# A pre-norm scan-and-MLP layer on 8 cores: the instruction order of all five engines made anew

**Profile.** How to read it: one execution, slowest core, us unless ns; L and a number is a source line. 1 busy time by engine, 2 the same in 40 slices (tenths; PEclk the granted TensorE clock), 3 DMA queues, 4 the chain that set the end, 5 groups by cost and what they waited for, 6 DMA issues and landing times.

```text
span 261.0 us, 3637 instructions; the slowest of 8 cores (257.4 to 261.0 us)
## 1 busy us (share of the span) xinstructions
PE 218.0 (84%) x1056; PEld 100.9 (39%) x1056; DVE 201.8 (77%) x334; ACT 170.9 (65%) x251; POOL 32.9 (13%) x59
## 2 busy tenths in 40 slices
PE   0047979999939872499999999999999999999983
PEld 0033434444324421245444444444444444443331
DVE  0488598599967893978999999798999889872143
ACT  2182389632169998879958589859577774457731
POOL 2434001000000000000000031223432110011100
PEclk9999999999979998589999999999999999999999
DMA  5799999999950593004845239322894954334364
GB/s 74 257 163 247 237 166 171 277 233 216 287 97 1 166 241 79 0 0 171 215 101 208 115 100 279 64 45 40 257 308 121 222 141 131 154 161 80 115 209 161
DMA packets 28810, 41.19 MB, mean 158 GB/s; under 512 B 22387, under 2 KB 22387, under 8 KB 26614
## 3 DMA queue, kind: packets, MB, share of 16 engines
q1 hardware_dynamic: 25376, 24.13, 31.8%
q0 software_dynamic: 3120, 16.78, 29.3%
q10 hardware_dynamic: 294, 0.05, 0.1%
HBM read 35.70 MB, written 8.39 MB: 169 GB/s over the span
## 4 chain that ended last, share of the span: by engine, by line
PE 52%; ACT 17%; DVE 13%; issue 11%; DMA 4%; ACTq 0%; DVEq 0%; SPq 0%
PE ps L484 17%; PE ps L421 13%; PE ps L449 11%; PE ps L464 9%; ACT xnT L619 3%; DMA xs<-x 3%; DVE bn L877 2%; DVE bn L878 2%; PE ps L479 2%; ACT xn L611 2%; ACT sq L635 2%; ACT xn L599 2%; ACT xn L609 2%; PE ps L407 2%; DVE tmp L959 1%
## 5 line engine op out<-in xcount | busy, mean ns | idle before, releaser
L421 PE MATMUL ps<-xnT,ws 128*128 128x512 bf16 x256 | 62.3, 402 | 3.7 <-ACT xnT L619 3.7
L484 PE MATMUL ps<-w,xnT 128*128 128x512 bf16 x256 | 57.9, 379 | 2.3 <-DMA xnT<-w 2.3
L421 PEld LDWEIGHTS ps<-xnT,ws 128*128 128x128 bf16 x256 | 25.9, 103 | 36.9 <-issue 11.4
L407 PE MATMUL ps<-ident_sb,xn 128*128 128x128 bf16 x128 | 11.8, 252 | 31.9 <-ACT xn L599 25.1
L484 PEld LDWEIGHTS ps<-w,xnT 128*128 128x128 bf16 x256 | 24.9, 98 | 32.9 <-issue 3.2
L435 PE MATMUL ps<-w,w 128*128 128x512 bf16 x128 | 29.6, 388 | 0.8 <-ACT xnT L619 0.8
L464 PE MATMUL ps<-wpb,hT 128*128 128x512 bf16 x128 | 29.9, 379 | 0.0
L449 PE MATMUL ps<-w,w 128*128 128x512 bf16 x128 | 28.8, 379 | 0.0
L631 ACT ACTIVATE ab<-ps 128x1024 f32<-128x1024 f32 x16 | 16.3, 1021 | 16.8 <-PE ps L421 16.8
L360 POOL TENSOR_SCALAR ve<-ss 128x1 f32<-128x1 f32 x16 | 7.7, 479 | 126.6 <-ACT xn L673 83.2
L407 PEld LDWEIGHTS ps<-ident_sb,xn 128*128 128x128 bf16 x128 | 9.7, 113 | 35.8 <-issue 34.4
(11 more groups left out here) (90 smaller groups left out, 305.7 us busy)
## 6 DMA issues: line engine op xcount, KB each, us to landing
w<-w_ffn POOLq DMA_DIRECT2D x8, 512.0 KB, 24.1
xs<-x POOLq DMA_DIRECT2D x2, 2048.0 KB, 34.4
xs<-x SPq DMA_DIRECT2D x2, 2048.0 KB, 9.0
y<-xs SPq DMA_DIRECT2D x8, 512.0 KB, 3.2
xs<-x SPq DMA_DIRECT2D x4, 512.0 KB, 9.7
ws<-w_scan POOLq DMA_DIRECT2D x4, 512.0 KB, 13.3
xs<-x POOLq DMA_DIRECT2D x2, 1024.0 KB, 16.3
w<-w_ffn1t POOLq DMA_DIRECT2D x2, 1024.0 KB, 30.5
```

The costliest lines, as they stand in the source:

```text
L407: mm = e.transpose(out[:, 128 * g:128 * (g + 1)], xn1[:, jt, 128 * g:128 * (g + 1)], ident[:, :])
L421: mm = e.matmul(pair("m", q, h, ep)[:, 512 * e2:512 * (e2 + 1)], ws[:, job, e2, g, :], xnT[:, q % 2, g, :], start=(g == 0), stop=(g == 7))
L484: mm = e.matmul(pair("f", q, jt)[:, 512 * c:512 * (c + 1)], xnT[:, q % 2, g, 128 * jt:128 * (jt + 1)], w123[:, g, 512 * c:512 * (c + 1)], ...
```

**Starting point.**

| what | before |
|---|---|
| median of 3 runs (lowest, highest) | 261.86 us (261.17, 278.79) |
| the profiled execution's own time | 262.68 us |
| its span, slowest of 8 cores | 261.0 us (others from 257.4) |
| TensorE busy | 218.0 us, 84% |
| VectorE busy | 201.8 us, 77% |
| ScalarE busy | 170.9 us, 65% |
| the chain that ended last | PE 52%, ACT 17%, DVE 13%, issue 11%, DMA 4% |

**Computes.**

```python
def rms_norm(x): return x * rsqrt(mean(square(x)) + EPS_RMS)
def attn(x, W_m, v_vec, W_proj, out_scale):     # x: (8, 2048, 1024), k = 256
    xn = rms_norm(x)
    M = (xn @ W_m.T).reshape(B, T, k, 2, 2)
    norms = sqrt(sum(square(M), axis=(-2, -1), keepdims=True))
    M = M / maximum(norms, 1e-06)
    S = parallel_prefix_matmul(M)               # S[t] = M[t] @ ... @ M[0], each 2 x 2
    h = matmul(S, v_vec[None, None]).reshape(B, T, k * 2)
    return x + out_scale * (h @ W_proj.T)
def ffn(x, weight, aux_weight1, aux_weight2, bias):
    h = x @ weight @ aux_weight1 @ aux_weight2
    return tanh(h + bias)
x = x + attn(layernorm(x), ...)
x = x + ffn(layernorm(x), ...)
```

**Patch.** No operation is added or removed. The lists of all five engines are in another order, and `pe_order` follows TensorE's (its hunk and SyncE's are left out here). On GpSimd's queue the third x (`load_first(2)`) is issued ahead of the last scan weight, and the fourth (`load_first(3)`) ahead of three quarters of w2. Three semaphores (norms, roots, scaled matrices) become one per half. Seven of the eight `scale_wp` steps move ahead, and most of the output additions of VectorE move behind the fourth scan.

```diff
@@ -169,7 +169,9 @@
         var_ready, lnr_ready, ln_ready = sem("var_ready"), sem("lnr_ready"), sem("ln_ready")
         xn01_ready = [[sem(f"xn{q}_ready{jt}") for jt in range(4)] for q in range(2)]
         xn_ready = sem("xn_ready")
-        n2_ready, inv_ready, normed = sem("n2_ready"), sem("inv_ready"), sem("normed")
+        n2_ready = [sem(f"n2_ready{h}") for h in range(2)]
+        inv_ready = [sem(f"inv_ready{h}") for h in range(2)]
+        normed = [sem(f"normed{h}") for h in range(2)]
         s1_ready, cast_done, scan_done = sem("s1_ready"), sem("cast_done"), sem("scan_done")
         sq2_ready, r2_ready, xn2_ready = sem("sq2_ready"), sem("r2_ready"), sem("xn2_ready")
         v2_ready = sem("v2_ready")
...
             def load_w1(i):
@@ -364,28 +381,41 @@
                                 OP.pow).then_inc(r2_ready, 1)
-            e.wait_ge(x_in[0][0], 16)
             load_ws(0)
             load_ws(1)
             load_first(1, 0)
+            load_first(1, 1)
             load_ws(2)
-            load_first(1, 1)
+            load_first(2)
             load_ws(3)
             load_w1(0)
+            load_w2(0)
             load_w1(1)
-            load_w2(0)
-            load_first(2)
-            for i in (1, 2, 3):
-                load_w2(i)
             load_first(3)
+            load_w2(1)
+            load_w2(2)
+            load_w2(3)
             load_w3(0)
-            for i in (1, 2, 3):
-                load_w3(i)
-            for n in range(6):
-                rstd2(n)
+            load_w3(1)
+            load_w3(2)
+            load_w3(3)
+            rstd2(0)
+            rstd2(1)
+            rstd2(2)
+            rstd2(3)
+            rstd2(4)
+            rstd2(5)
             load_last()
-            for n in range(6, 16):
-                rstd2(n)
+            rstd2(6)
+            rstd2(7)
+            rstd2(8)
+            rstd2(9)
+            rstd2(10)
+            rstd2(11)
+            rstd2(12)
+            rstd2(13)
+            rstd2(14)
+            rstd2(15)
         def tensor_program(e):
...
@@ tensor_program @@
             scan_in(1, 1, 0)
+            scan_in(1, 1, 1)
+            turn(2, 0)
+            turn(2, 1)
             fold1(0)
-            scan_in(1, 1, 1)
             fold1(1)
             fold1(2)
             fold1(3)
-            turn(2, 0)
+            turn(2, 2)
             fold1(4)
-            turn(2, 1)
+            turn(2, 3)
             fold1(5)
-            turn(2, 2)
             fold1(6)
-            turn(2, 3)
             fold1(7)
             scan_in(2, 0, 0)
+            scan_in(2, 0, 1)
+            scan_in(2, 1, 0)
+            scan_in(2, 1, 1)
+            fold2(0)
             turn(3, 0)
-            scan_in(2, 0, 1)
+            fold2(1)
             turn(3, 1)
-            scan_in(2, 1, 0)
+            fold2(2)
             turn(3, 2)
-            scan_in(2, 1, 1)
             turn(3, 3)
-            fold2(0)
-            fold2(1)
+            fold2(3)
             scan_in(3, 0, 0)
-            fold2(2)
             scan_in(3, 0, 1)
-            fold2(3)
             scan_in(3, 1, 0)
+            fold2(4)
+            scan_in(3, 1, 1)
             proj(0, 0)
-            scan_in(3, 1, 1)
             proj(0, 1)
-            fold2(4)
             proj(0, 2)
+            proj(0, 3)
+            proj(1, 0)
+            proj(1, 1)
             fold2(5)
-            proj(0, 3)
             fold2(6)
-            proj(1, 0)
             fold2(7)
-            proj(1, 1)
+            proj(1, 2)
+            proj(1, 3)
             ffn(0, 0)
-            proj(1, 2)
             ffn(0, 1)
-            proj(1, 3)
             ffn(0, 2)
+            ffn(0, 3)
+            ffn(1, 0)
             proj(2, 0)
-            ffn(0, 3)
             proj(2, 1)
-            ffn(1, 0)
             proj(2, 2)
+            proj(2, 3)
             ffn(1, 1)
-            proj(2, 3)
             ffn(1, 2)
             ffn(1, 3)
-            for jt in (0, 1, 2):
-                ffn(2, jt)
-            for jt in (0, 1, 2):
-                proj(3, jt)
+            ffn(2, 0)
+            ffn(2, 1)
+            proj(3, 0)
+            proj(3, 1)
+            proj(3, 2)
+            proj(3, 3)
+            ffn(2, 2)
             ffn(2, 3)
-            proj(3, 3)
-            for jt in range(4):
-                ffn(3, jt)
+            ffn(3, 0)
+            ffn(3, 1)
+            ffn(3, 2)
+            ffn(3, 3)
...
@@ scalar_program @@
                 e.activation(ab[:, q % 2, 2 * ep:2 * ep + 2, :, h, :],
                              src[:, :].rearrange("p (e a u) -> p e a u", e=2, a=2), AF.Copy)
                 if q >= 1:
-                    e.wait_ge(normed, 2 * (q - 1) + h + 1)
+                    e.wait_ge(normed[h], q)
                 e.activation(sq[:, h, 2 * ep:2 * ep + 2, :],
                              src[:, :].rearrange("p (e t) -> p e t", e=2),
                              AF.Square).then_inc(sem_free("m", q, h, ep), 1)
             def inverse(q, h):
-                e.wait_ge(n2_ready, 2 * q + h + 1)
+                e.wait_ge(n2_ready[h], q + 1)
                 step(e.activation(sq[:, h, 1, :], sq[:, h, 0, :], AF.Ln))
                 e.activation(sq[:, h, 0, :], sq[:, h, 1, :], AF.Exp,
-                             scale=-0.5).then_inc(inv_ready, 1)
+                             scale=-0.5).then_inc(inv_ready[h], 1)
             def cast(q):
@@ -698,7 +734,9 @@
                                      AF.Tanh).then_inc(half_read, 1)
                     return
                 wait_full(e, "f", q, jt)
-                if n >= NBT:
+                if n < NBT:
+                    e.wait_ge(normed[n // 2], NQ)
+                else:
                     e.wait_ge(y_ready, n - NBT + 1)
                 e.activation(bt[:, n % NBT, :], pair("f", q, jt)[:, :],
                              AF.Tanh).then_inc(sem_free("f", q, jt), 1)
...
-            m_out(0, 1, 0)
             turned_out(1, 2)
             turned_out(1, 3)
+            m_out(0, 1, 0)
             m_out(0, 1, 1)
+            rstd(2, 0, 4)
+            inverse(0, 1)
             m_out(1, 0, 0)
-            inverse(0, 1)
             m_out(1, 0, 1)
             m_out(1, 1, 0)
-            inverse(1, 0)
+            apply1(2, 0)
+            apply1(2, 1)
+            m_out(1, 1, 1)
+            apply1(2, 2)
+            turned_out(2, 0)
+            apply1(2, 3)
+            stats_act(3, 0)
+            turned_out(2, 1)
             fold1_out(0)
-            rstd(2, 0, 4)
-            apply1(2, 0)
-            m_out(1, 1, 1)
             fold1_out(1)
             inverse(1, 1)
-            apply1(2, 1)
+            inverse(1, 0)
+            turned_out(2, 2)
             fold1_out(2)
-            apply1(2, 2)
-            turned_out(2, 0)
             fold1_out(3)
-            apply1(2, 3)
-            turned_out(2, 1)
-            stats_act(3, 0)
+            turned_out(2, 3)
             fold1_out(4)
-            turned_out(2, 2)
             stats_act(3, 1)
+            scale_wp(0)
             fold1_out(5)
-            turned_out(2, 3)
             stats_act(3, 2)
+            stats_act(3, 3)
+            scale_wp(1)
+            scale_wp(2)
             fold1_out(6)
+            fold1_out(7)
+            m_out(2, 0, 0)
+            m_out(2, 0, 1)
+            rstd(3, 0, 4)
+            apply1(3, 0)
             cast(0)
-            stats_act(3, 3)
-            rstd(3, 0, 4)
-            fold1_out(7)
-            apply1(3, 0)
+            m_out(2, 1, 0)
+            m_out(2, 1, 1)
             apply1(3, 1)
-            m_out(2, 0, 0)
+            apply1(3, 2)
+            scale_wp(3)
+            scale_wp(4)
             turned_out(3, 0)
-            apply1(3, 2)
-            m_out(2, 0, 1)
+            fold2_out(0)
+            apply1(3, 3)
+            inverse(2, 1)
             turned_out(3, 1)
-            apply1(3, 3)
-            m_out(2, 1, 0)
+            scale_wp(5)
+            scale_wp(6)
+            turned_out(3, 2)
+            turned_out(3, 3)
+            fold2_out(1)
+            fold2_out(2)
             inverse(2, 0)
-            turned_out(3, 2)
-            scale_wp(0)
-            m_out(2, 1, 1)
-            scale_wp(1)
-            turned_out(3, 3)
-            fold2_out(0)
-            scale_wp(2)
-            scale_wp(3)
-            inverse(2, 1)
-            scale_wp(4)
-            fold2_out(1)
-            for i in (5, 6, 7):
-                scale_wp(i)
-            fold2_out(2)
+            scale_wp(7)
+            fold2_out(3)
             m_out(3, 0, 0)
+            m_out(3, 0, 1)
             cast(1)
-            m_out(3, 0, 1)
-            fold2_out(3)
             m_out(3, 1, 0)
-            inverse(3, 0)
+            m_out(3, 1, 1)
+            fold2_out(4)
...
@@ vector_program @@
                 e.wait_ge(v_step, done["n2", q, h])
                 e.scalar_tensor_tensor(s[:, 0, :], s[:, 0, :], 1e-19, s[:, 1, :],
```

(285 more changed lines are left out.)

100 lines of the change are left out of this document (35 added, 65 removed), and 22 rows, old and new, of the table order.

**Predicted.** TensorE was taken as the limit where the change acts, with the scan having to keep up. From 261.9 us, 17 for holes and slow matmuls and 2 near the end came off, 4 for new holes went on: 247 us, range 239 to 257.

**Effect.** Change in run time: -5.4%.

| what | before | after |
|---|---|---|
| median of the runs | 261.88 us (4 runs) | 247.56 us (247.05 to 247.82, 4 runs) |
| ratio to before, 95% interval | 1 | 0.946 [0.9431, 0.9488] |
| span of the profiled execution, slowest core | 261.0 us | 246.3 us |
| TensorE busy | 218.0 us, 84% | 213.7 us, 87% |
| VectorE busy | 201.8 us, 77% | 201.8 us, 82% |

The change made the kernel 5.4% faster. Executions in the chip's slower state, such as the one of 278.79 us among the four of before, are left out of every ratio.

What follows compares the result with a forecast made beforehand.

Steps and rivals of the forecast that it cites:

- 17 us of holes and slow matmuls: TensorE, third and fourth x: holes of 4.67, 1.95 and 8.32 us plus 2.1 us slow matmuls close, up to 17 us.
- their statistics and scaling come earlier, so their transposes find their input: VectorE and ScalarE, third and fourth x: earlier loads and normalization let TensorE's transposes find input, closing the 17 us.
- the scan must keep up, and additions go behind it: VectorE: most output additions move behind the fourth scan, so the fourth projection starts well before 227.6 us.
- 2 us for a hole near the end: TensorE near the end: the 1.68 us hole should close too, counted as 2 us won.
- 4 us set aside for new holes: About 4 us given back: a ScalarE root waiting for VectorE ahead of second-fold drains, and later weights.
- The way to no gain: First fold: w1 and w2 land late, a 10 us or longer hole, about 262 us; chance within 2%: 0.11.

**Why the prediction came true, and where its steps did not.**

The forecast was 247 us, in a range of 239 to 257; measured were 247.56 us, 0.946 [0.9431, 0.9488] of before. The direction and the place were right. Several terms were not, and they cancelled: that the figure was met to 0.6 us is luck.

**The main cause.** In the kernel before, the chain that ended last stays on TensorE from 108 to 229 us, and TensorE came late to that stretch because it had waited for the third and the fourth normalized x. The change closed these holes. Counted on TensorE from its first scan job: to the first scan job of the third quarter it needed 74.2 us before (21.94 to 96.14) and 64.06 after (26.51 to 90.57). From there to the point where all scan jobs and five blocks of the second fold are done, it needed 57.8 us before (50.9 us to 147.0 us, and 6.9 us for one scan job and one fold block, which stood later in the list) and 47.2 us after (to 137.78). That is 10.1 and 10.6 us, 20.7 in all. From there to the end of its last block both needed 102.6 to 102.7 us. The first scan job comes 4.6 us later, which leaves 16.2 us at TensorE's last block, and the end behind that block grew from 4.4 to 5.9 us, where the last two stores take 4.3 us (median) to land instead of 2.5: 14.7 us of span. The prediction had added up 17 us won on these holes, 2 us won near the end and 4 us given back; measured were 20.7 us, nothing, and 4.6 and 1.5 us lost at the two ends that had no term.

**The step "17 us of holes and slow matmuls" was mis-sized a little.** It named three holes of 4.67, 1.95 and 8.32 us and 2.1 us of a slow scan block. The same stretch gave 20.7 us, although 2.3 us of waits stand in it in the kernel after (1.02, 0.53, 0.41 and 0.37 us). Smaller holes went too (0.78 us, and 2.5 us between the first two quarters' jobs), and more slow matmuls, such as the fold block behind the 4.67 us hole (4.57 us instead of 3.62). The slow scan block was a matter of the granted clock: in the kernel before its mean is 0.64 from 108 to 115 us, right behind the 8.32 us in which TensorE did nothing, and in the kernel after it is 1.00 from 90 to 112 us (busy time per stretch):

```profile
108.00:115.00 7.00, 6.92 (x33) 3.44 (x34) 6.27 (x14) 5.20 (x6) 0.00 (x0) 0.64 0.00 0
```

```profile
90.00:112.00 22.00, 22.00 (x113) 10.30 (x112) 19.95 (x40) 20.66 (x31) 0.53 (x1) 1.00 0.17 25
```

The columns are the stretch and its length, then busy us and instructions of PE, PEld, DVE, ACT and POOL, the granted clock, the DMA share and GB/s. Taken by single microseconds, the clock of before is 0.50 (1.2 GHz, the lower of its two levels) from 108 to 113 us and 1.00 (2.4 GHz) from 114 us on. The Trainium skill, "TensorE: Matmul & The Clock Gate" (Part 1: The HAM clock gate), says that the low level is the default and that activity releases it; the two rows agree with that.

**The step "their statistics and scaling come earlier, so their transposes find their input" held for the third x and failed for the fourth.** The step says that the third and the fourth x are loaded and normalized earlier. For the third x it needs both halves of the change. With the new load order alone, all other lists as before, the kernel took 264.1 us, and the holes stayed; with the third x's statistics and scaling earlier as well it took 256.9 us, and the 4.7 us hole was gone. (The prediction put all three holes on the path that ended last. That chain runs over VectorE and ScalarE from 39 to 108 us, so only the last hole can be read from it; the 7.2 us between these two runs show that the first one counted as well.) With all of the change but the load order it took 263.0 us, since VectorE stood 14.55 us for the third x. In the old queue the third x was issued at 19.96 us behind the weights of the first fold and needed 36.2 us to land; issued at 24.66 us ahead of them it needs 11.2 us. The Trainium skill, "DMA: Bandwidth & Descriptors" (Two DMAs through the same engine are not ordered), says that within one queue of one engine descriptors start in order; the two landing times agree.

The fourth x is hardly earlier against TensorE. ScalarE's timelines, the end of its statistics and its first scaling, before and after:

```profile
103.67 0.20 ACT L613 ACTIVATE mv<-ssx 128x1 f32<-128x1 f32 x1
...
106.70 2.37 ACT L599 ACTIVATE xn<-xs,bxn,lnr 128x1024 bf16<-128x1024 f32 x2 [0.97 <-DVE bxn L899]
```

```profile
93.34 0.20 ACT L649 ACTIVATE mv<-ssx 128x1 f32<-128x1 f32 x1
...
101.26 1.24 ACT L635 ACTIVATE xn<-xs,bxn,lnr 128x1024 bf16<-128x1024 f32 x1 [0.42 <-DVE bxn L944]
```

The statistics end 10.3 us earlier, but the scaling starts only 5.4 us earlier, since ScalarE's new list puts weight scalings and the drains of two fold blocks and two scan jobs between them; and TensorE begins the third quarter's scan jobs 5.6 us earlier as well. With the third x early but TensorE's old order the hole was 8.33 us, as before. What closed it in the kernel after is TensorE's own list: three more scan jobs and a fold block stand ahead of the transpose. With that transpose alone put back by three blocks the kernel took 254.2 us, 0.9673 of before, and the hole measured 5.01 us. So this part is worth some 5.6 us (0.9673 less 0.946, times 262), and the prediction gave it to the earlier statistics. Whether a scaling right behind the statistics would have closed the hole as well was not run.

**The step "the scan must keep up, and additions go behind it" was right, and binding.** With four output additions of 1.2 us each put back ahead of the fourth scan's last step, the kernel took 253.1 us instead of 247.6. In the kernel after, TensorE begins the fourth projection without a wait, 0.65 us after the scan's result; with the additions ahead it stood 4.16 us for it. VectorE and TensorE arrive there together. This fits the chain that ended last, which from 33 to 194 us runs over VectorE and ScalarE in the kernel after, though TensorE is 98% busy from 94 to 209 us.

**The sum had no term for the start of the kernel.** Three bias steps now stand ahead of VectorE's first statistics, which begin at 13.79 us instead of 9.57. VectorE's timeline of the kernel after shows it standing for the bias rows first:

```profile
10.86 0.78 DVE L1105 CAST bias<-brow 128x1024 bf16<-128x1024 f32 x1 [10.86 <-DMA brow<-bias_row]
11.74 1.22 DVE L1109 TENSOR_TENSOR brow<-brow,bias 64x1024 f32<-64x1024 f32 x1
13.07 0.69 DVE L1112 CAST bias<-brow 64x1024 bf16<-64x1024 f32 x1
13.79 0.69 DVE L922 BATCH_NORM_STATS2 bn<-xs 128x6 f32<-128x512 f32 x1
```

With the bias steps back behind the first x the kernel took 244.45 us, 0.9326 of before. So this part of the change made the kernel slower, by some 3.5 us (0.946 less 0.9326, times 262).

**The other two terms.** The 2 us for a hole near the end came to nothing: that hole closed, but the stretch from the middle to TensorE's last block is as long as before, with 1.5 us of new holes of 0.2 to 0.7 us in it. Of the 4 us set aside for new holes, these 1.5 us came, 0.9 us around the first fold (0.53 and 0.41), and 0.37 us behind the drains of the second fold, where a ScalarE root was to be the large one; the 20.7 us already have the last two taken off. The way to no gain, by weights that land after the first fold needs them, did not come about: that fold has no wait for a DMA in the kernel after.

**What stays open.** With the load order and the third x's earlier norm alone the kernel took 256.9 us, and the 9.3 us from there to the kernel after are not split cleanly. They hold the 3.5 us that the later start cost, so the rest of the change won about 12 to 13 us. Undoing TensorE's order in one place costs 5.6 us and undoing the place of four additions 5.5 us, but the two can't simply be added, as either alone delays the fourth projection (209.95 us in the kernel after) to 218.5 and 214.2 us. In the run of 256.9 us the fourth scan's result came at 221.1 us and TensorE's fourth projection began at 222.2 us, so either engine alone could have won little there; this is read from the trace and was not run. Building the same up from the kernel before failed: with only the scan jobs pulled ahead, ScalarE's drains spread the hole (258.6 us), and with the additions moved as well but SyncE's list left, the transposes of the second half stood behind stores (280.4 us).

**What to carry to other kernels.**

Ask of every hole not only when its input could be there, but what else that engine could do first: the wait for an input that comes late can be filled by putting ready blocks ahead of it. Here a load moved up gained nothing until the list that uses it was moved up, and lists moved up ahead of their load only moved the wait, so judge both together; the same goes for a list that holds stores and transposing DMAs in one order. Look at the first microseconds of a reordered program too, since a small step put ahead of the first statistics shifts every engine.

**What had not been expected of the hardware.**

The longer waits of TensorE cost more than their length on that engine. With four additions put back ahead of the fourth scan's last step, a wait of 4.16 us was followed by four projections in 9.67 us instead of 7.15, so it cost 6.7 us there; the granted clock was 0.50 from 214 to 218 us. With the fourth x's first transpose put back by three blocks, a wait of 5.01 us was followed by two scan jobs in 8.57 us instead of 7.07, with the clock at 0.50 from 102 to 105 us. With the scan jobs pulled ahead in the kernel that has the third x early, three waits of 2.2 to 2.9 us, with a short group of transposes between each two, were followed by two fold blocks of 8.20 us together, for which the kernel before needs 7.07 at full clock; here the clock was 0.50 from 108 to 118 us.
